# Graph network, row gathers: the chunks fetched row by row from SP go back to the gathers of POOL

### Which function is being tuned?

```python
def _rgcn_conv(x, src, dst, edge_type, edge_weight, W, root, bias):
    xj = x[src]
    m = jnp.zeros((xj.shape[0], W.shape[2]), dtype=x.dtype)
    for r in range(W.shape[0]):
        mask = (edge_type == r).astype(x.dtype)[:, None]
        m = m + mask * (xj @ W[r])
    m = m * edge_weight[:, None]
    out = jax.ops.segment_sum(m, dst, num_segments=x.shape[0])
    return out + x @ root + bias
...
h = jnp.maximum(_layernorm(x, axis=-1), 0.0)
# ew: edge_weight scaled to 0..1; h1 = relu(_rgcn_conv(h, ..., ew, W1, root1, b1))
x = x + _rgcn_conv(h1, src, dst, edge_type_4, ew, W2, root2, b2)
h = jnp.maximum(_layernorm(x, axis=-1), 0.0)
agg = segment_sum(edge_weight[:, None] * h[src], dst, num_segments=x.shape[0])
x = x + (agg @ W.T + b)
```

### Which lines change?

SP fetches no rows. Its lists of row numbers, the two `spare` buffers and their semaphores are gone; POOL gathers all 16 chunks of every unit, and PE reads every chunk from `rows`. SP's program becomes three plain loops; in the first round the load of a pair of tiles into `h_rows` now follows the load of the same pair into `x_rows`, behind the store of the table, and one wait of PE for `x_rows` goes. The rest stays.

```diff
-        def by_sp(r, u):
-            return u % SE == SE - 1 and (r > 0 or u >= SE)
-        def is_single(r, u, k=SK):
-            return k == SK and by_sp(r, u)
...
             if u == NU - 1:
                 eng.wait_ge(s_tail[k], 16 * (r + 1))
-            elif is_single(r, u, k):
-                n = single_number(r, u // SE)
-                so_far = len(range(n, single_number(r, 0 if r else 1) - 1, -2))
-                eng.wait_ge(s_single[r][n % 2], 16 * P * so_far)
-            elif k == SK and u % RING == RING - 1:
-                eng.wait_ge(rows_signal(u, k), single_gathers(r, u))
             elif k % CG < CG - 1:
...
+            for t in range(NT):
                 eng.wait_ge(s_fin_a, t + 1)
                 eng.dma_start(table1[t * P:(t + 1) * P, :], wide_row_of(t, t % 2)).then_inc(s_stored[t % 2], 16)
+                if t % 2 == 1 and t - 1 + XR < NT:
+                    eng.wait_ge(s_own, t + 1)
+                    load_pair(x_rows, x, t - 1 + XR, s_load)
+                    load_pair(h_rows, table0, t - 1 + XR, s_hload)
...
-                for p in range(lo, hi, OB):
-                    found = nc.values_load_multi_w_load_instructions(
-                        numbers[j:j + 1, p:p + OB], engines=(mybir.EngineType.SP,), min_val=0, max_val=table.shape[0] - 1,
-                        skip_runtime_bounds_check_because="the lists name nodes of the graph alone")[1]
-                    for k in range(OB):
-                        eng.dma_start(single_buffer(n)[p + k:p + k + 1, :], table[bass.ds(found[k], 1), 0:D]
-                                      ).then_inc(s_single[r][n % 2], 16)
...
-                    if not is_single(r, u, k):
-                        gather(table, v * UC + k, rows_signal(u, k))
+                    gather(table, v * UC + k, rows_signal(u, k))
...
             def own_in(t, s, x_slot):
-                if isinstance(t, int):
-                    eng.wait_ge(s_load[x_slot // 2], loaded_by(t, t // XR))
                 wait(eng, s_own_sb, t)
...
-                                ins = eng.matmul(half_ps[v % 2 * 2 + h][:, q % 2 * RW:(q % 2 + 1) * RW], chunk_rows(0, u, q * CG + k),
+                                ins = eng.matmul(half_ps[v % 2 * 2 + h][:, q % 2 * RW:(q % 2 + 1) * RW], rows[:, v * UC + q * CG + k, :],
...
-                            ins = eng.matmul(agg_of(u, v, q)[:, q * W:(q + 1) * W], chunk_rows(r, u, q * CG + k), window[:, slot, :],
+                            ins = eng.matmul(agg_of(u, v, q)[:, q * W:(q + 1) * W], rows[:, slot, :], window[:, slot, :],
```

More of the change, by code:

```diff
@@ L14 @@
 EARLY = 6
-OB = 8
-SE = 8
 LEAD = 2
@@ L39, in build @@
     NI = -(-NU // RING)
-    NO = NU // SE
     last_units = NU - (NI - 1) * RING
@@ L47, in build @@
     RAW = RING * UG
-    SK = UC - CG
     LASTQ = NG - (NU - 1) * UG - 1
@@ L84, in build @@
         rows = sb("rows", [P, NSLOT, D])
-        spare = sb("spare", [P, 2, D])
-        single_src, single_code = sb("single_src", [NO, P], i32), sb("single_code", [NO, P], i32)
         win = sb("win", [P, WIN])
@@ L152, in build @@
         s_begun = sem("s_begun")
-        s_single = [[sem(f"s_single{r}{b}") for b in range(2)] for r in range(3)]
-        s_single_code = sem("s_single_code")
-        s_single_list = sem("s_single_list")
         s_idx_part, s_agg_part = sem("s_idx_part"), sem("s_agg_part")
@@ L259, in wait_rows @@
                 eng.wait_ge(s_row[v * UG + k // CG][k % CG], 16 * both * (r * per_round + u // RING + 1))
[L261 to L265, removed]
         def paced(r, u, k):
@@ L383, in _ @@
                 eng.dma_start(to, fr).then_inc(s_weights, 16)
[L385 to L388, removed]
             for b in range(NB):
@@ L398, in _ @@
                 load_pair(h_rows, table0, t, s_hload)
-            def table1_out(t):
+            for t in range(NT):
                 eng.wait_ge(s_fin_a, t + 1)
                 eng.dma_start(table1[t * P:(t + 1) * P, :], wide_row_of(t, t % 2)).then_inc(s_stored[t % 2], 16)
[L405 to L415, removed]
+                if t % 2 == 1 and t - 1 + XR < NT:
+                    eng.wait_ge(s_own, t + 1)
+                    load_pair(x_rows, x, t - 1 + XR, s_load)
+                    load_pair(h_rows, table0, t - 1 + XR, s_hload)
+            for t in range(0, NT, 2):
                 s = t // 2 % 2
@@ L427, in load_x2 @@
                               ).then_inc(s_load[s // 2], 16)
[L429 to L441, removed]
+            for s in range(2):
+                eng.wait_ge(s_stored[s], stored_by(2, s, 0))
+            eng.wait_ge(s_own, NT)
+            for t in range(0, XR, 2):
+                load_x2(t)
+            for t in range(0, NT, 2):
                 s = t // 2 % 2
@@ L481, in singles @@
[L481 to L516, removed]
@@ L1013, in _ @@
             with eng.Else():
-                eng.wait_ge(s_clear, 1)
-                eng.sem_inc(s_half, 2 * NU)
-                eng.sem_inc(s_agg, 2 * NU)
                 for r in range(3):
@@ L1143, in clear_rest @@
                 eng.memset(acc[:, ZB * BT * P:ACC], 0.0).then_inc(s_zero, 1)
-            eng.wait_ge(s_single_list, 32)
-            eng.scalar_tensor_tensor(out=single_code[:, :], in0=single_src[:, :], scalar=float(R), in1=single_code[:, :],
-                                     op0=ALU.mult, op1=ALU.add).then_inc(s_single_code, 1)
             eng.wait_ge(s_flag, 1)
```

### What did one profiled run look like?

How to read it: one execution, slowest core, us unless ns; L and a number is a source line. 1 busy time by engine, 2 the same in 40 slices (tenths; PEclk the granted TensorE clock), 3 DMA queues, 4 the chain that set the end, 5 groups by cost and what they waited for, 6 DMA issues and landing times.

```text
span 5848.9 us, 49840 instructions
## 1 busy us (share of the span) xinstructions
PE 3187.2 (54%) x11399; PEld 2549.8 (44%) x11399; DVE 1413.2 (24%) x5036; ACT 438.9 (8%) x1183; POOL 4398.1 (75%) x4662
## 2 busy tenths in 40 slices
PE   3766666766666544444444444444444444444444
PEld 3645554555555433333333333334444444444443
DVE  7433333333333221222222212211111111111111
ACT  5111111111111000000000000000000000000000
POOL 7777777777777677777777777777777777777777
PEclk7888778787887655555555555555555555555555
DMA  6222222222222222222222222222222222222222
GB/s 171 81 74 73 72 74 73 72 74 73 75 71 73 63 59 61 61 61 59 61 61 59 61 61 59 61 59 59 61 61 59 61 61 60 60 61 61 59 61 58
DMA packets 272680, 391.83 MB, mean 67 GB/s; under 512 B 85491, under 2 KB 185368, under 8 KB 272376
## 3 DMA queue, kind: packets, MB, share of 16 engines
q0 software_dynamic: 148928, 305.30, 18.5%
q1 hardware_dynamic: 123448, 83.30, 4.7%
HBM read 336.92 MB, written 51.34 MB: 66 GB/s over the span
## 4 chain that ended last, share of the span: by engine, by line
POOL 72%; issue 23%; PE 2%; DMA 1%; DVE 1%; ACT 1%; SPq 0%; POOLq 0%; DVEq 0%; ACTq 0%
POOL rows L534 72%; DMA rows<-table,idx 1%; PE bank L926 1%; PE bank L844 0%; ACT acc L604 0%; PE bank L866 0%; DVE stats L1046 0%; DVE win L1286 0%; SPq L337 0%; SPq L348 0%; DMA win<-in_dst_dram 0%; ACT rows L604 0%; PE bank L823 0%; ACT acc L645 0%; PE bank L859 0%
## 5 line engine op out<-in xcount | busy, mean ns | idle before, releaser
L534 POOL DMA_INDIRECT rows<-table,idx x4590 | 4333.2, 944 | 1421.7 <-issue 1392.7
L968 PE MATMUL bank<-win,rows 128*128 128x48 f32 x6204 | 1842.4, 424 | 1984.0 <-DMA rows<-table,idx 1962.4
L968 PEld LDWEIGHTS bank<-win,rows 128*128 128x128 f32 x6204 | 1497.1, 317 | 2334.1 <-DMA rows<-table,idx 2317.4
L926 PE MATMUL bank<-win,rows 128*128 128x192 f32 x3104 | 864.3, 411 | 633.0 <-DMA rows<-table,idx 485.8
L926 PEld LDWEIGHTS bank<-win,rows 128*128 128x128 f32 x3104 | 609.9, 232 | 839.8 <-DMA rows<-table,idx 657.7
L1167 DVE TENSOR_TENSOR acc<-acc,bank 128x48 f32 x1173 | 238.2, 203 | 1117.1 <-PE bank L844 965.3
L1286 DVE TENSOR_SCALAR win<-iota,key,sw_col 128x192 f32<-128x192 f32 x1563 | 501.9, 391 | 23.6 <-PE bank L859 21.9
L664 ACT ACTIVATE tile_T<-acc 128x128 f32<-128x128 f32 x196 | 60.4, 309 | 2908.6 <-DVE acc L1167 2908.6
L844 PE MATMUL bank<-sums,W1s 128*128 128x192 f32 (+1 forms) x784 | 225.6, 456 | 0.4 <-ACT sums L712 0.4
L1229 DVE TENSOR_SCALAR idx<-src_col 128x16 int32<-128x16 int32 x98 | 17.3, 179 | 860.2 <-PE bank L968 860.2
L1316 DVE TENSOR_TENSOR bank<-bank,rel 128x384 f32<-128x384 f32 x392 | 218.5, 557 | 0.5
(11 more groups left out here) (115 smaller groups left out, 1169.1 us busy)
## 6 DMA issues: line engine op xcount, KB each, us to landing
rows<-table,idx POOLq DMA_INDIRECT x4590, 2.5
spare<-table SPq DMA_DIRECT2D x4480, 0.5 KB
table<-st SPq DMA_DIRECT2D x146, 256.0 KB, 2.4
x_rows<-table SPq DMA_DIRECT2D x49, 128.0 KB, 2.6
x_rows<-in_x_dram SPq DMA_DIRECT2D x48, 128.0 KB, 3.0
h_rows<-table SPq DMA_DIRECT2D x48, 128.0 KB, 2.5
out_dram<-st SPq DMA_DIRECT2D x48, 128.0 KB, 2.1
acc<-in_x_dram SPq DMA_DIRECT2D x13, 448.0 KB, 7.3
```

Of the source, the lines that this page charges most:

```text
L534: eng.indirect_dma_start(out=rows[:, slot, :], out_offset=None, in_=table[:, :], in_offset=bass.IndirectOffsetOnAxis(ap=idx[:, slot:slot + ...
L926: ins = eng.matmul(half_ps[v % 2 * 2 + h][:, q % 2 * RW:(q % 2 + 1) * RW], chunk_rows(0, u, q * CG + k), wide[:, v % 2, q * CG + k, :], st ...
L968: ins = eng.matmul(agg_of(u, v, q)[:, q * W:(q + 1) * W], chunk_rows(r, u, q * CG + k), window[:, slot, :], start=(k == 0), stop=(k == n - 1))
```

### How fast was the old version?

| | |
|---|---|
| time, median of 3 (lowest to highest) | 5849.66 us (5849.45 to 5852.4) |
| the profiled execution's own time / its span | 5850.71 us / 5848.9 us |
| busy: PE / PE weight loads | 3187.2 us (54%) / 2549.8 us (44%) |
| busy: DVE / ACT | 1413.2 us (24%) / 438.9 us (8%) |
| busy: POOL | 4398.1 us (75%), 4662 instructions |
| 16 DMA queues: gathers / queue of SP | 18.5% / 4.7% of the span |

### What did the forecast say?

The prediction took POOL's issue of gathers to bound the kernel from beginning to end. 35 added gathers x 1.248 = 43.7 us on 5849.7 us, with nothing given back, made 5893.3 us, 0.75% slower, range 5888 to 5899 us.

### Faster or slower?

Run time went up by 0.74%.

| | before | after |
|---|---|---|
| median of 8 runs each, side by side | 5850.53 us | 5894.15 us |
| lowest to highest | 5849.35 to 5852.4 us | 5891.22 to 5896.97 us |
| ratio, 95% interval | | 1.0074 [1.0063, 1.0085] |
| the profiled execution / its span | 5850.71 / 5848.9 us | 5898.36 / 5896.2 us |

The change makes the kernel 43.6 us slower, 0.74%, with an interval of 37 to 50 us (0.63% and 0.85% of 5850.5).

What follows compares the result with a forecast made beforehand.

Steps and rivals of the forecast that it cites:

- POOL's issue of gathers bounds the kernel: Whole kernel: the chain that ended last is 72% POOL and 23% issue, with 2% on PE.
- The price of one gather is busy time plus issue: On POOL: 944 ns busy plus about 0.30 us of issue, 1.247 us each; 35 x 1.248 = 43.7 us added.
- SP's fetches cost nothing, so their end gives nothing back: POOL's gathers keep their pace whether SP fetches beside them or not, so removing 4480 single-row DMAs saves POOL nothing.
- two stretches with one pace: POOL's gathers: 31 steps in 38.7 us during SP's single rows, 56 in 69.9 us after the last, 1.248 us each.
- The forecast's rival: SP's DMAs slow POOL's gathers; without them each is 10 ns shorter, giving back 47 us, ending at 5847 us; within 0.2%: 0.03.
- SP's new order of loads: First round: the later load of h_rows can cost PE a microsecond or two in a unit, which POOL should not see.
- The round ends keep their waits: At the two round ends, where the next table is stored, POOL's waits of 11.0 and 8.4 us stay.

### Why was the prediction right?

The forecast was 5893.3 us, the median is 5894.15 us. That they lie within 1 us is in part luck, as the measured difference of 43.6 us has an interval of 37 to 50.

**POOL's issue of gathers bounds the kernel.** The forecast took this from the chain of waits, 72% POOL and 23% issue behind it, and from POOL's idle time, in which the largest waits for anybody else are 11.0 and 8.4 us at the round ends. It held. The main cause of the slowdown is the number of gathers POOL issues, 4689 in place of 4654, at 1.248 us each: with the 35 added gathers alone left out of the changed kernel it took 5848.55 us, the time of the kernel before (0.9999, interval 0.9989 to 1.0008), and with the 35 gathers alone added to the kernel before, SP's fetches staying, it took 5892.45 us (1.0073), as the whole change does. The mirror of it, 35 chunks more on SP and as many gathers fewer, took 39.8 us off (interval 30 to 49). Kernels whose counts on POOL differ by 35 lie within 3 us of a line of 43.7 us a step; only the one in which SP came late does not:

| gathers on POOL | single rows by SP | time |
|---|---|---|
| 4618 | 9088 (SP late, POOL held for 41 us) | 5850.8 us |
| 4619 | 8960 | 5809.5 us |
| 4654 | 4480 | 5850.5 us |
| 4654 | 0 (35 chunks left out) | 5848.6 us |
| 4689 | 4480 | 5892.5 us |
| 4689 | 0 (the change) | 5894.2 us |

(Not all ran on one chip; the medians of the kernel before beside them were 5849.3 to 5850.5 us.)

**The price of one gather is busy time plus issue.** 944 ns alone would have given 33.0 us, under the lower end of what was measured (37 us). The 0.30 us between two gathers, which the profile lists as idle and puts down to "issue", is paid for each as well, and 35 x 1.248 = 43.7 us is what came.

**SP's fetches cost nothing, so their end gives nothing back.** The forecast read it from two stretches with one pace, 1.248 us a step with single rows running and after the last of them. The first of these was thinner evidence than the forecast made it: SP issued rows in only 16 of its 40 us. But the 12 steps inside those 16 us took 14.98 us, 1.248 us each as well:

```profile
2512.52 15.87 SPq L478 DMA_DIRECT2D spare<-table  x32
2552.58 15.89 SPq L478 DMA_DIRECT2D spare<-table  x32
```

Over six traces a step took 1.2471 to 1.2489 us, and did not follow the number of single rows: 1.2471 and 1.2484 with none, 1.2475 and 1.2489 with 4480, 1.2474 with 8960, 1.2472 with 9088. The forecast's rival, by which each gather would get 10 ns shorter without SP's fetches, asks for much more than the 2 ns over which these spread, and the whole kernel showed none of the 47 us that it would have given back. The Trainium skill, page "DMA: Bandwidth & Descriptors", section "Issuing engines are not separate DMA queues", says that the DMAs of all issuing engines run on the same 16 DMA engines, and that issuing from several saves only the issuing engine's own time. The traces agree: 1.25 us of POOL's time per gather is saved or spent and nothing else. The same section calls that time usually small beside the DMA; here it sets the end, while the gathers keep the 16 engines busy for 18.4% of the span.

**SP's new order of loads is not seen.** The forecast allowed PE a microsecond or two in a unit for the later load of `h_rows`, not passed on. That was too much, but it is no term of the sum: PE waited for `h_rows` 2.9 us in all. The changed kernel without its 35 gathers has that order, and is at the time of before.

**The round ends keep their waits.** The second did (8.4 and 8.4 us). The first took 13.6 us in the profiled execution of the changed kernel, 11.0 before. This 2.6 us the forecast did not have. No run ties it to the change: the changed kernel with its 35 gathers left out had 11.1 us, and so had the kernel with all gathers and all of SP's fetches. It goes with the clock granted in that stretch (below).

What the forecast didn't say is when its own reading would have failed in the other direction: moving work off POOL pays 1.248 us a chunk only while SP is in time. With 71 chunks fetched by SP in place of 35, the 44.9 us that fewer gathers should have saved were met by 41 us in which PE held POOL, and the kernel took 5850.8 us. SP's first rows stood behind a wait that ended at 150.2 us, and its stores of the next table behind those rows, the first at 166.2 us in place of 135.3. PE waited 34 us for ACT, which waited for those stores, and 17.6 us for rows that were not there. With the first chunk of the first round left to POOL, both kinds of waits were gone from that round but for 0.5 us, and the kernel was 39.8 us faster than before.

### What carries over to other kernels?

Where the chain of waits is one engine issuing DMAs from end to end, price a change by counting its DMAs, and take for each the step from one start to the next (here 944 + 304 ns), not the busy time; a helper that issues a hundredth of the work on an idle engine is worth exactly the issues it takes away, however inefficient it is by itself (here 128 issues of 0.5 us, 64 us of SP, for 1.25 us of POOL). Such a helper pays only while it ends before it is needed, and while what stands behind it in its engine's program ends in time too: look at the first use after each start and each round, where it has not worked ahead yet. Here the first chunk of the first round, begun four passes of SP's loop earlier and with a wait in front, cost what 36 chunks had saved. And compare the pace with and without the helper in the trace of before; where it is the same, taking the helper away gives nothing back.

### What did the runs show of the hardware?

SP issued a single 512-byte row with its number read from a register every 0.5 us (12 in 6.06 us, 64 in 32.4 us in the kernel with 70 such chunks), and up to 8960 of them beside the gathers left both POOL's 944 ns and the 2.5 us from issue to landing of a gather as they were. On the 16 DMA engines the packets of SP's queue took 4.5% of the span with no single row, 4.6 and 4.7% with 4480, and 4.8 and 4.9% with 9088 and 8960. The share of the gathers' queue does not follow the number of single rows: 18.4 and 18.5% in the changed kernel and the one before, but 20.8% in the changed kernel with 35 gathers left out, which has no single row either, and 20.5 to 20.7% in the other three. What sets it was not asked; the time of a kernel did not follow it.

The end of the first round is, in the kernel before, a chain from a gather that starts to land at 1945.2 us through PE, DVE and ACT to the table's being stored at 1960.7 us, and in the six traces its length goes with the granted clock. Windows of the kernel before and of the changed one over that work (engines' busy us and counts, granted clock, DMA):

```profile
1945.00:1962.00 17.00, 10.52 (x49) 7.08 (x49) 8.09 (x24) 4.74 (x12) 4.72 (x5) 1.00 0.19 66
```

```profile
1955.00:1976.00 21.00, 14.76 (x53) 9.93 (x52) 7.64 (x24) 5.21 (x14) 5.91 (x7) 0.84 0.21 73
```

In the kernel before the clock was granted in full there, all of it at 2.4 GHz, and POOL waited 11.0 us; in the changed one it was 0.84 in the mean of these windows, so part of the work ran at 1.2 GHz, and POOL waited 13.6 us. Windows that cover POOL's wait alone (1949.5 to 1961 us in the kernel before, 1961.5 to 1975.4 us in the changed one) say it more sharply: the clock was 1.00 in the three traces with a wait of 11.0 or 11.1 us (the kernel before, the changed one with 35 gathers left out, the kernel before with the 35 gathers added), 0.86 in the one with 12.0 us (70 chunks on SP), and 0.82 and 0.81 in the two with 13.6 us (71 chunks on SP, and the changed kernel). No run set the clock, so this is a match in six traces and not an experiment.

Left open: why a step was 1.2484 and 1.2489 us in the two profiled executions with 4689 gathers, each above its kernel's median by 4 to 5 us, and 1.2471 to 1.2475 us in the others. The difference is in POOL's busy time, 944.9 ns of a gather in these two against 943.8 to 944.1; the idle time behind it is the same 0.30 us. One nanosecond is about 4.6 us of the whole, so differences of this size between runs of one kernel may be no more than that; no run isolated it.
